# Fused attention and convolution stage: new order of work on TensorE, ScalarE, VectorE and GpSimd, and other PSUM banks for the turned integers

### Which function is being tuned?

```python
x = x + tanh(g_xattn[0]) * L0_xattn(layernorm(x), ctx, ctx)   # 16 heads of 8
x = x + tanh(g_ffn[0])   * L0_ffn(layernorm(x))               # 8 experts, best 2
x = x + tanh(g_xattn[1]) * L1_xattn(layernorm(x), ctx, ctx)   # 16 heads of 64
x = x + tanh(g_ffn[1])   * L1_ffn(layernorm(x))

# L1_xattn
f = einsum('bhqd,bhkd->bhqk', fq, fk) / sqrt(64) + where(mask == 0, -1e9, 0)
attns = einsum('bhqk,bhkd->bhqd', softmax(f), fv)
return attns.reshape(batch, seq_q, 1024) @ out_w.T + out_b

# L1_ffn
h = bit_linear(x, w1)            # rows rounded to 8-bit integers, weights to -1, 0, 1
h = silu(depthwise_conv1d(h))    # 3 taps along the sequence, 512 channels
return bit_linear(h, w2)
```

### Which lines change?

On TensorE `scores` moves up behind `values`, and `turn_back` and the second half of `project_q` move ahead of `values`; `project_v` comes behind the scores. `project_out` waits for each half of its input by itself. The integers and their steps are turned behind `project_out` and go to the two banks of the scores in place of banks M and F. ScalarE takes the exponentials as the first piece of a step, and `take_o` behind `take_z`. VectorE takes `sums` and `invert` first, then new statistics, the first portion of small operations and `scale`; `collect` moves back, and `residual` moves behind `add_bias` and `tops`. GpSimd normalises ahead of its fetches in every step.

```diff
@@ bank
             if stage == "xq":
-                return ("M", psM[:, 2:4, :]) if t // G4 < INT_GROUPS else ("F", psF[:, :])
+                return ("S", flat(psS[:, 0, :, :])) if t // G4 < INT_GROUPS else ("F", psF[:, :])
+            if stage == "steps":
+                return "S", flat(psS[:, 1, :, :])
@@ scores
                 wait(pe, s["scores_out"], t)
+                g = min((t + LX - FX - 1) // G4 + 1, INT_GROUPS)
+                wait(pe, s["xqT_ready"], g)
+                wait(pe, s["steps_ready"], g)
@@ project_out
-                pe.wait_ge(s["OT_ready"], 2 * t + 2)
                 take_bank("M", s["x_new"], t + 1)
                 for i in range(HP):
+                    if i % 4 == 0:
+                        pe.wait_ge(s["OT_ready"], 2 * t + i // 4 + 1)
@@ turn_xq
-                take_bank(name, s["xqT_ready"], g + 1)
                 if g < INT_GROUPS:
+                    pe.wait_ge(s["scores_out"], min(G4 * g + FX - LX + 1, NT))
                     ps = halves(ps, BF16)
+                else:
+                    take_bank(name, s["xqT_ready"], g + 1)
@@ turn_steps
-                take_bank("F", s["steps_ready"], g + 1)
+                ps = bank("steps", G4 * g)[1]
@@ TensorE, one step
                     project_q(tx, 0)
+                if tb is not None:
+                    turn_back(tb)
+                if tx is not None:
+                    project_q(tx, 1)
                 if tt is not None:
                     values(tt)
                 if tx is not None:
-                    project_q(tx, 1)
-                if tb is not None:
-                    turn_back(tb)
+                    scores(tx)
                 if tv is not None:
                     project_v(tv, 0)
                     project_v(tv, 1)
-                if tx is not None:
-                    scores(tx)
                 if tb is not None:
                     project(tb)
-                if k >= FX and (k - FX) % G4 == 0 and k - FX < NT:
+                if k >= FX and (k - FX) % G4 == 0 and INT_GROUPS <= (k - FX) // G4 < NG:
                     turn_xq((k - FX) // G4)
-                if k >= FX and (k - FX) % G4 == 0 and (k - FX) // G4 < INT_GROUPS:
-                    turn_steps((k - FX) // G4)
                 if tt is not None:
                     project_out(tt)
+                if k >= FX and (k - FX) % G4 == 0 and (k - FX) // G4 < INT_GROUPS:
+                    turn_xq((k - FX) // G4)
+                    turn_steps((k - FX) // G4)
                 if th is not None:
                     turn_h(th)
@@ ScalarE, one step
+                if tv is not None:
+                    exps(tv)
                 if tx is not None:
                     take_k(tx, 0)
-                if tt is not None:
-                    take_probs(tt, 0)
                 if tile(k - 1, FT) is not None:
                     rounding(tile(k - 1, FT))
                 if tx is not None:
                     take_xnT(tx)
                 if tt is not None:
+                    take_probs(tt, 0)
                     take_probs(tt, 1)
                 if tx is not None:
                     take_k(tx, 1)
-                if tv is not None:
-                    exps(tv)
                 if n is not None:
                     centre(n)
                 if tx is not None:
                     take_q(tx, 0)
+                if n2 is not None:
+                    tanh(n2)
+                if tx is not None:
+                    take_q(tx, 1)
+                if tb is not None:
+                    take_z(tb)
                 if tt is not None:
                     take_o(tt, 0)
-                if tx is not None:
-                    take_q(tx, 1)
-                if tt is not None:
                     take_o(tt, 1)
-                if n2 is not None:
-                    tanh(n2)
-                if tb is not None:
-                    take_z(tb)
@@ VectorE, one step
+                if tv is not None:
+                    sums(tv)
+                    invert(tv)
                 if to is not None:
                     new_stats(to)
-                for t in collects.get(k, []):
-                    collect(t)
                 small(k, 0)
-                if tile(k, LN) is not None:
-                    layernorm(k)
                 if n is not None:
                     scale(n)
+                if tile(k, LN) is not None:
+                    layernorm(k)
                 small(k, 1)
-                small(k, 2)
-                if tv is not None:
-                    sums(tv)
-                    invert(tv)
                 if n is not None:
                     conv_left(n)
                     conv_right(n)
-                small(k, 3)
                 if n2 is not None:
                     twice_silu(n2)
-                small(k, 4)
-                if tb is not None:
-                    residual(tb)
+                for t in collects.get(k, []):
+                    collect(t)
+                small(k, 2)
                 if tx is not None:
                     add_bias(tx)
                     tops(tx)
+                small(k, 3)
+                if tb is not None:
+                    residual(tb)
+                small(k, 4)
                 if tt is not None:
                     add_x(tt)
@@ GpSimd, one step
-                if k >= 6:
-                    for t in fetches.get(k, []):
-                        fetch(t)
                 if tv is not None:
                     normalise(tv)
-                if k < 6:
-                    for t in fetches.get(k, []):
-                        fetch(t)
+                for t in fetches.get(k, []):
+                    fetch(t)
```

More of the change, by code:

```diff
@@ L1349, in turn_steps @@
                 pe.wait_ge(s["xq_ready"], g + 1)
-                take_bank("F", s["steps_ready"], g + 1)
+                ps = bank("steps", G4 * g)[1]
                 for i in range(G4):
                     t = G4 * g + i
-                    last = nc.tensor.transpose(psF[:, i * P:(i + 1) * P], inv[:, t:t + 1].broadcast_to([P, P]), ident[:])
+                    last = nc.tensor.transpose(ps[:, i * P:(i + 1) * P], inv[:, t:t + 1].broadcast_to([P, P]), ident[:])
                 last.then_inc(s["steps_ps"], 1)
@@ L1502, in take_steps @@
                 wait(act, s["h_scaled"], FM * (g - 1))
-                nc.scalar.activation(step[:, g % 2, :], psF[:, :], ACT.Copy).then_inc(s["steps_ready"], 1)
+                nc.scalar.activation(step[:, g % 2, :], bank("steps", G4 * g)[1], ACT.Copy).then_inc(s["steps_ready"], 1)
             def centre(n):
@@ L1794, in _ @@
                 n, n2, th, tb = tile(k, FH), tile(k, FH + 1), tile(k, FT), tile(k, FB)
-                if to is not None:
-                    new_stats(to)
-                for t in collects.get(k, []):
-                    collect(t)
-                small(k, 0)
-                if tile(k, LN) is not None:
-                    layernorm(k)
-                if n is not None:
-                    scale(n)
-                small(k, 1)
-                small(k, 2)
                 if tv is not None:
@@ L1808, in _ @@
                     invert(tv)
+                if to is not None:
+                    new_stats(to)
+                small(k, 0)
+                if n is not None:
+                    scale(n)
+                if tile(k, LN) is not None:
+                    layernorm(k)
+                small(k, 1)
                 if n is not None:
```

### What did one profiled run look like?

The page is one execution under the profiler, slowest core; times in us unless marked ns, Lnnn a source line. Parts: engine busy times, 40 slices in busy tenths (PEclk is TensorE's granted clock), DMA queues, the critical chain, the costliest instruction groups (busy, mean ns, idle before and its releaser), DMA issues.

```text
span 1604.8 us, 51344 instructions
## 1 busy us (share of the span) xinstructions
PE 1465.6 (91%) x20166; PEld 1219.8 (76%) x20222; DVE 1180.5 (74%) x3120; ACT 991.4 (62%) x2018; POOL 697.6 (43%) x611
## 2 busy tenths in 40 slices
PE   5999999999749999995899999999999999999987
PEld 2677777777648989985778777887878777888864
DVE  5688888899723222234688999989999899988875
ACT  3687777876224444442466676766667766677756
POOL 2234666676621111153665545444545554333310
PEclk9999999998569999998999999999999999999999
DMA  9999960000167878861110000000000000000000
GB/s 294 395 388 386 381 237 25 25 31 25 47 205 224 261 238 268 246 189 32 30 26 19 18 20 22 24 24 22 22 22 25 22 22 22 12 13 12 14 9 24
DMA packets 97661, 173.36 MB, mean 108 GB/s; under 512 B 12320, under 2 KB 44960, under 8 KB 97168
## 3 DMA queue, kind: packets, MB, share of 16 engines
q1 hardware_dynamic: 84816, 144.05, 27.3%
q0 software_dynamic: 11600, 25.65, 4.8%
q10 hardware_dynamic: 1008, 0.40, 0.1%
HBM read 79.41 MB, written 90.64 MB: 106 GB/s over the span
## 4 chain that ended last, share of the span: by engine, by line
PE 24%; DVE 18%; issue 8%; ACT 2%; POOL 1%; DMA 0%; ACTq 0%; DVEq 0%; another core or an unknown queue 0%; POOLq 0%
PE L1psY L1290 5%; PE L1psY L1283 5%; PE L1psM L1332 3%; PE L1psS L1301 3%; DVE L1sc L1708 3%; PE L1psT L1324 2%; DVE L1den L1719 2%; PE L1psY L1275 2%; DVE x L1600 1%; DVE L1am L1770 1%; DVE L1psF L1741 1%; POOL yr L1866 1%; DVE L1hc L1749 1%; DVE X L1785 1%; DVE X L1603 1%
## 5 line engine op out<-in xcount | busy, mean ns | idle before, releaser
L1004 ACT ACTIVATE GhT<-GpsH,Gwx 128x256 f32<-128x256 f32 (+1 forms) x312 | 117.8, 443 | 157.5 <-PE GpsH L972 157.5
L1851 POOL TENSOR_TENSOR L1sc<-L1sc,L1top 128x1024 f32<-128x1024 f32 x64 | 121.9, 1905 | 212.7 <-DVE L1top L1715 212.7
L1463 ACT ACTIVATE L1KT<-L1psY 128x512 f32<-128x512 f32 x128 | 77.6, 606 | 219.6 <-PE L1psY L1275 218.0
L1856 POOL TENSOR_TENSOR L1sc<-L1sc,L1rden 128x1024 f32<-128x1024 f32 x64 | 121.9, 1905 | 176.8 <-DVE L1rden L1724 176.8
L855 POOL TENSOR_TENSOR L0sc<-L0sc,L0top 128x1024 f32<-128x1024 f32 x64 | 121.8, 1902 | 159.2 <-DVE L0top L564 159.1
L1283 PE MATMUL L1psY<-L1xnT,L1WQ 128*128 128x128 f32 x1024 | 141.4, 281 | 15.7 <-ACT L1xnT L1458 15.4
L1021 DVE TENSOR_TENSOR yg<-GpsY,Gwx 128x256 f32<-128x256 f32 (+1 forms) x78 | 30.3, 389 | 165.5 <-DMA rows_out<-yg 101.3
L1275 PE MATMUL L1psY<-cx,L1WK 128*128 128x128 f32 x1024 | 137.3, 278 | 10.8 <-DVE L1identh L1791 10.8
L861 POOL DMA_INDIRECT rows_in<-L0xr,slot x128 | 124.7, 974 | 37.7 <-issue 30.1
L1108 POOL DMA_DIRECT2D rows_out<-yg x78 | 42.8, 548 | 222.6 <-issue 222.6
L1290 PE MATMUL L1psY<-L1WV,cx 128*64 128x512 f32 x512 | 128.0, 618 | 12.1 <-ACT L1QT L1468 12.0
(11 more groups left out here) (325 smaller groups left out, 3664.3 us busy)
## 6 DMA issues: line engine op xcount, KB each, us to landing
Gwx<-in_experts SPq DMA_DIRECT2D x78, 579.0 KB, 4.5
rows_in<-L0zero SPq DMA_DIRECT2D x1, 33792.0 KB, 92.8
rows_out<-L0zero SPq DMA_DIRECT2D x1, 33792.0 KB, 188.4
Gxg<-rows_in SPq DMA_DIRECT2D x57, 128.0 KB, 3.8
rows_out<-yg POOLq DMA_DIRECT2D x57, 128.0 KB, 4.0
cx<-in_ctxT SPq DMA_DIRECT2D x64, 64.0 KB, 2.0
out<-X SPq DMA_DIRECT2D x64, 64.0 KB, 1.8
L0ctxT<-in_ctxT SPq DMA_DIRECT2D x1, 2560.0 KB, 19.6
```

Of the source, the lines that this page charges most:

```text
L1004: nc.scalar.activation(hT[:, u, m, 0:blocks(t) * P], psH[:, u, m, 0:blocks(t) * P], ACT.Gelu, bias=wx[:, w, ob1 + m:ob1 + m + 1]).then_inc ...
L1851: nc.gpsimd.tensor_tensor(sc[:, t % SR, :, :], sc[:, t % SR, :, :], broad(top[:, t % 2, :]), ALU.subtract).then_inc(s["shifted"], 1)
L1856: nc.gpsimd.tensor_tensor(sc[:, t % SR, :, :], sc[:, t % SR, :, :], broad(rden[:, t % 2, :]), ALU.mult).then_inc(s["probs_ready"], 1)
```

### How long did it take before?

| | before |
|---|---|
| median of three runs | 1604.48 us (1587.22 to 1606.78) |
| the profiled execution | 1606.53 us, span 1604.8 us |
| PE busy | 1465.6 us (91%) |
| VectorE (DVE) busy | 1180.5 us (74%) |
| ScalarE (ACT) busy | 991.4 us (62%) |
| GpSimd (POOL) busy | 697.6 us (43%) |

### What did the forecast say?

PE and VectorE, both nearly full in a 12.7 us step, were taken as the bound; stalls behind GpSimd's passes, partly falling into waits, add 0.3 us over 60 steps, 18 us: 1622 us, range 1560 to 1675.

### Faster or slower?

Slower: a run takes 6.9% more time than it did.

| | before | after |
|---|---|---|
| median (10 runs each) | 1597.07 us | 1708.79 us |
| ratio after to before | | 1.069, 95% interval 1.0644 to 1.0735 |
| span of the profiled execution | 1604.8 us | 1704.5 us |
| DVE busy over the span | 1180.5 us | 1276.6 us |
| PE busy over the span | 1465.6 us | 1466.1 us |

The account below looks back on a forecast made before the run.

Parts of the forecast that it names:

- Neither engine could give more than 0.7 us a step: Fused stage: PE idles 0.7 us and VectorE 0.9 of a 12.7 us step, limiting any gain to about 40 us.
- Small operations wait for a pass to end: VectorE portions behind `invert` and `tops`, where GpSimd's 1.90 us pass begins: lose about 1.3 and up to 1.7 us.
- `collect` gets 0.37 us back: On VectorE, the first addition of `collect` (721 ns against its twin's 352) no longer waits for a pass.
- VectorE waits for the exponentials in the fourth step: One step in four, VectorE waits for shift and exponential, about 3.2 us behind `tops`, with 1.8 us of work.
- A step grows by 0.2 to 0.9 us: Net effect on the fused stage's step; 0.3 us taken, times 60 steps gives 18 us, so 1622 us.
- A ring from the scores over VectorE, GpSimd and the whole of ScalarE's step back to the scores: Exponentials first close this loop, summed at 11.9 us without any wait, with the delayed `scale` in it.
- PE nearly full at 12.1 us a step: Opposite case: small operations slip ahead of passes or stall in idle time; 1570 us; faster by over 2% given 0.28.
- operations that only touch SBUF wait for a pass: VectorE beside GpSimd: such operations wait for the pass to end; one small operation took 0.75 us against 0.15.

### Why the forecast had the right sign and missed the size

The forecast was a loss of 18 us, to 1622 us, by operations of VectorE that GpSimd holds; measured were 1708.79 us, a loss of 111.7.

**The main cause.** The change put two portions of VectorE's small operations right behind `invert` and right behind `tops`, where a pass of GpSimd of 1.90 us begins. An operation on 4 elements a row, 0.16 us when free, then took 1.8 to 1.9 us. With the portions moved there and nothing else, the kernel before went from 1596.07 to 1697.71 us, nearly the 1708.79 us of the whole change. With the whole change VectorE, already busy for 93% of the stage, went from 0.9 us of held time a step to 2.6, and the step from 12.7 to 14.5 us. Taking the portions out of the passes again gave back 53 of the 112 us, so the holds are not all that the change lost.

**The second cause, behind it.** With the portions taken out of the passes, the changed kernel still took 1655.64 us, and with `layernorm` taken out too 1661.12, some 60 us more than the kernel before. The change put the exponentials at the head of ScalarE's step. So the whole way from one tile's mask over `tops`, shift, exponentials and the pieces behind them to the next tile's mask became one ring, a chain that comes back to its own beginning one tile later and cannot turn faster than its pieces; with the holds gone it turned in 13.7 us in the turn read from the chain, against a step of 12.7 us before. With the orders of TensorE, ScalarE and GpSimd as changed but VectorE's as before, the kernel took 1712.78 us at a VectorE busy for only 79% of the time. The two losses, 102 us and 115 us each by itself, add up to far more than the 112 us of the whole, as they would if whichever way is longer sets the step. The 115 us contain something that the changed kernel lacks, a wait for `project` ahead of the mask, and some of TensorE's clock (granted at 0.95 to 0.97). That ScalarE's place for the exponentials closes the ring is read from these chains; a kernel with that one move alone was not run. Nor was one in which only the integers are turned at their old place (ScalarE waited 1.8 us for them in one step of four, right ahead of the exponentials), or only GpSimd has its old order.

Point by point:

- *Neither engine could give more than 0.7 us a step.* Nothing measured speaks against this bound on the gain: TensorE idled 5% before, and the change took no work away.
- *Small operations wait for a pass to end, 1.3 us behind `invert` and up to 1.7 us behind `tops`, in three steps of four.* Right in place and sign and, over both places, roughly in size: groups with means of 1.29 to 1.86 us stood there, and most held operations behind `invert` lost 1.6 us. All holds together were 2.6 us a step, where these make 2.25.
- *`collect` gets 0.37 us back.* Right: 721 to 369 ns.
- *VectorE waits for the exponentials in the fourth step.* Not seen to matter: its idle time ahead of the sums was 5.8 us in 33 steps.
- *A step grows by 0.2 to 0.9 us; 0.3 taken, since parts of the stall fall into waits; 18 us in all.* This is the step that failed. A step grew by 1.9 us. The stalls named just before sum to (1.3 + 1.7) x 3/4 = 2.25 us a step; less the 0.37 of `collect` and the 0.9 that VectorE idled, 1.0 us were left by the forecast's own rows, already above its upper bound. And they didn't fall into idle time: VectorE idled nearly as much after (13.5 of 160 us) as before (11.4), since its waits (9.5 us ahead of `largest`, 8.5 ahead of the convolution, in 480 us) lie at other places than the holds.
- *A ring from the scores over VectorE, GpSimd and the whole of ScalarE's step back to the scores, 11.9 us without any wait.* That sum, just under the step, was taken as harmless. The rings that the chains show share its part from mask to exponentials, and go on otherwise: over half of ScalarE's step and VectorE's convolution, 13.7 us with almost no holds, or over queries, scores, value projection and `project`, 14.5 us. The forecast had neither.
- *PE nearly full at 12.1 us a step, as the way to the other side.* No kernel here came near it. TensorE's new order did help, though: with the scores put back behind the value projection, and `turn_back` behind the values, the changed kernel took 1761.52 us.

The Trainium skill, "SBUF — State Buffer", section "SBUF: two separate sides", says that GpSimd and VectorE share one pair of ports as an exclusive lock, held for the whole instruction, against VectorE instructions in a 2-port perf mode or with two SBUF inputs, the latter where the GpSimd instruction reads SBUF. This trace agrees: the holds lasted up to a whole pass, 1.90 us, and ended with it.

### What carries over to other kernels?

Lay VectorE's order against GpSimd's passes by what each operation reads: behind the instruction that releases a pass, put operations that read PSUM, statistics or operations on one element a row, and keep two-input and multi-element scalar operations on SBUF, however small, for the time after it; a group of tiny tiles with a mean near the length of a GpSimd pass is such a hold, though the profile counts it as busy. When stalls are added up for a forecast, take them off only against idle time at the same place. Before moving a long-latency piece to the head of an engine's step, sum every ring from it back to itself, also those over other engines: here the one that was summed, 0.8 us under the step, was not the one that came to set it.

### What did the runs show of the hardware?

The forecast had said that operations that only touch SBUF wait for a pass. That was too wide. In the changed kernel with VectorE's order of before, GpSimd's pass ran from 1209.19 to 1211.09 us, and VectorE's timeline inside it was this:

```profile
1209.95 0.15 DVE L1784 TENSOR_SCALAR L1step<-L1am 128x1 f32<-128x1 f32 x1
1210.13 0.16 DVE L1786 RECIPROCAL L1scl<-L1step 128x1 f32<-128x1 f32 x1
1210.21 0.20 DVE L1787 TENSOR_SCALAR L1inv<-L1step,F_scale 128x1 f32<-128x1 f32 x1
1210.33 0.28 DVE L1740 BATCH_NORM_STATS2 L1stats<-X 128x6 f32<-128x128 f32 x1
1210.53 0.72 DVE L1607 SCALAR_TENSOR_TENSOR x<-yr,weight,X 128x128 f32<-128x128 f32 x1
1211.28 0.35 DVE L1610 SCALAR_TENSOR_TENSOR X<-yr,weight,x 128x128 f32<-128x128 f32 x1
```

Operations of `tensor_scalar` on one element a row, a reciprocal and `bn_stats` all ran through the pass on SBUF operands, undisturbed. The `scalar_tensor_tensor` with two SBUF inputs waited for its end. An earlier pass of the same kernel, from 1202.47 to 1204.37 us, had these beside it:

```profile
1202.99 0.74 DVE L1765 SCALAR_TENSOR_TENSOR L1hc<-L1psF,F_taps,L1hc 128x504 f32<-128x504 f32 x1
1203.65 0.75 DVE L1630 TENSOR_SCALAR L1nv<-L1nv 128x4 f32<-128x4 f32 x1
```

The convolution's addition, with one input in PSUM and one in SBUF, took its usual 0.74 us. A `tensor_scalar` with one input and 4 elements a row, 0.16 us when free, ended only with the pass (1204.40), and one of the kernel after was held for 1.90 us, while above one with 1 element was not. The Trainium skill, "Advanced Engine Details and Errata", section VectorE Performance Modes, wants source and destination in SBUF, with major dimensions that are both even, or both odd, above 1 and equal, for the two-port mode, and says that this mode and GpSimd block each other. The difference between 4 elements and 1 in these rows agrees with that.
